# One program for a convolution block and the first FFN layer, with the block sums on GpSimd

**Profile.** One profiled execution on the slowest core, in us unless ns is written; L12 is line 12 of the kernel. 1 busy time (PEld: TensorE's weight loads), 2 busy tenths in 40 slices (PEclk: granted clock), 3 DMA queues, 4 the chain that ended last, 5 costly groups with the idle time before them and its releaser, 6 DMA issues. The chain is left out here.

```text
span 2348.5 us, 30065 instructions; the slowest of 8 cores (2290.6 to 2348.5 us)
## 1 busy us (share of the span) xinstructions
PE 2144.2 (91%) x11664; PEld 1132.0 (48%) x11664; DVE 1028.3 (44%) x1560; ACT 419.8 (18%) x736; POOL 133.6 (6%) x252
## 2 busy tenths in 40 slices
PE   2899999999999988989883999999999979799799
PEld 1665444444444437767661444444444434344344
DVE  6886353443534435999996444444420100100101
ACT  2442110111101006545550111111110000000000
POOL 0000000000000000001000000000000000000000
PEclk9999999999999999999996999999999989899899
DMA  7784321222212328334400654545465455544541
GB/s 199 202 216 106 70 43 39 54 41 54 41 33 53 59 54 131 68 80 92 83 19 19 107 80 73 81 73 81 73 147 95 95 107 81 112 90 86 116 77 63
DMA packets 104636, 199.22 MB, mean 85 GB/s; under 512 B 56880, under 2 KB 57008, under 8 KB 100528
## 3 DMA queue, kind: packets, MB, share of 16 engines
q0 software_dynamic: 33552, 119.59, 30.6%
q1 hardware_dynamic: 70944, 77.71, 11.6%
...
HBM read 266.51 MB, written 29.36 MB: 126 GB/s over the span
## 5 line engine op out<-in xcount | busy, mean ns | idle before, releaser
L816 PE MATMUL ps<-w,a 128*128 128x512 bf16 x2048 | 450.5, 383 | 49.0 <-DVE xr L859 49.0
L800 PE MATMUL ps<-xn_own,w 128*128 128x512 bf16 x2048 | 445.0, 379 | 9.3 <-PEq L494 9.3
L816 PEld LDWEIGHTS ps<-w,a 128*128 128x128 bf16 x2048 | 201.8, 99 | 297.1 <-issue 60.5
L800 PEld LDWEIGHTS ps<-xn_own,w 128*128 128x128 bf16 x2048 | 198.7, 97 | 255.6 <-issue 13.5
L323 PE MATMUL ps<-xn_halo,w 128*128 128x410 bf16 (+1 forms) x1280 | 224.5, 336 | 1.8 <-ACT xn_halo L467 1.8
L334 PE MATMUL ps<-xn_halo,w 128*128 128x512 bf16 x1024 | 223.7, 378 | 0.0
L859 DVE TENSOR_TENSOR xr<-ps,xr 128x512 f32<-128x512 f32 x32 | 22.0, 688 | 447.7 <-PE ps L825 447.7
L837 DVE TENSOR_SCALAR fw<-ps 128x512 f32<-128x512 f32 x128 | 88.5, 692 | 230.1 <-PE ps L800 230.1
L323 PEld LDWEIGHTS ps<-xn_halo,w 128*128 128x128 bf16 x1280 | 123.9, 97 | 101.1 <-issue 2.0
L429 DVE SCALAR_TENSOR_TENSOR kv<-ps,cons,kconv 128x512 bf16<-128x512 f32 x96 | 72.0, 750 | 224.2 <-PE ps L334 224.2
L598 PE MATMUL ps<-ssm,tab_f 128*128 128x256 bf16 x1024 | 129.8, 290 | 40.9 <-ACT X L622 29.6
...
## 6 DMA issues: line engine op xcount, KB each, us to landing
w<-w POOLq DMA_DIRECT2D x128, 512.0 KB, 5.6
...
```

Of the source, the lines that this page charges most:

```text
L800: mm = E.matmul(bank(j % 8), w[i % 4][:, 128 * h:128 * h + 128], xo[:, o:o + 512], start=(h == 0), stop=(h == 15))
L816: mm = E.matmul(bank(tc), a[:, 1024 * c + 128 * tc:1024 * c + 128 * tc + 128], w[i % 4][:, 512 * k:512 * k + 512], start=(c == 0), stop=False)
```

**Old kernel.**

| what | value |
|---|---|
| time, median of 3 runs | 2348.87 us (2344.79 to 2415.6) |
| the profiled execution's own time | 2350.06 us |
| span of the slowest core (core 6) in it | 2348.5 us |
| spans of all cores | 2290.6 to 2348.5 us |
| mean granted TensorE clock of the cores | 0.971 to 0.984 |
| TensorE busy, core 6 | 2144.2 us (91%) |
| VectorE busy, core 6 | 1028.3 us (44%) |
| ScalarE busy, core 6 | 419.8 us (18%) |
| GpSimd busy, core 6 (DMA issues alone) | 133.6 us (6%) |

**Task.**

```python
xn = _layernorm(x)
# attention part: a long convolution
q, k, v = (einsum('blh,eh->ble', xn, W) + b for W, b in ((Wq, bq), (Wk, bk), (Wv, bv)))   # then 'bel'
q = _dwconv(q, convq_w, convq_b)          # three taps, causal
k = _dwconv(k, convk_w, convk_b)
kv = k * v
y = irfft(rfft(kv, n=2*L) * rfft(ssm_kernel, n=2*L))[..., :L]
y = (y + kv * D_skip[None, :, None]) * q
attn = einsum('blh,eh->ble', y.transpose(0, 2, 1), Wo) + bo
# FFN part, on the same xn
h = einsum('bsd,fd->bsf', xn, W1)
a = gelu(clip(round(h / 0.1), -32768, 32767) * 0.1)
ffn = einsum('bsf,df->bsd', a, W2)
out = x + attn + ffn
```

**Modification.** The three blocks become one program for each engine, without barriers between them. Six tiles of the first FFN layer run ahead of the convolution, two more in each of its eight passes, and the others behind it, around the last inverse. The sums and differences of token blocks (sumdiff) move from VectorE to GpSimd, in that engine's order between the loads of the filter and of weights. To make room, the convolution's buffers shrink: X has four slots for five blocks of a pass, KH two for four, the sums two for three, the filter four for eight, and the rounding tile two for four. The steps of a pass are now made in the pass itself, not one pass later. The first kvt loads are issued while K and V are still being computed. In the last stage ScalarE issues the stores of the output, and SyncE only the loads of x.

```diff
-            for i in range(NG + 1):
-                if i < NG:
-                    sumdiff(i, 0)
-                if i >= 1:
-                    step(i - 1, 3)
-                if i < NG:
-                    sumdiff(i, 1)
-                    dfold(i)
-                if i >= 2:
-                    gate(i - 2)
-                if i >= 1:
-                    step(i - 1, 2)
-                if i < NG:
-                    sumdiff(i, 2)
-                if i >= 1:
-                    step(i - 1, 1)
-                if i < NG:
-                    sumdiff(i, 3)
-                if i >= 1:
-                    step(i - 1, 0)
-                    ch = combine(i - 1, ch)
-                if i < NG:
-                    sumdiff(i, 4)
-            gate(NG - 1)
...
-        X = [mem.at(f"X{i}", A + 61440 + 4096 * i, 2048) for i in range(5)]
-        KH = [mem.at(f"KH{i}", A + 81920 + 6144 * i, 3072) for i in range(4)]
...
+    k.fw = [mem.at(f"fw{i}", M + 10240 + 2048 * i, 512, F32) for i in range(2)]
+    k.ssm = [mem.at(f"ssm{i}", A + 45056 + 2048 * i, 1024) for i in range(4)]
+    k.sd = [[mem.at(f"sd{i}{j}", A + 69632 + 4096 * i + 2048 * j, 1024) for j in range(2)] for i in range(2)]
+    k.X = [mem.at(f"X{i}", A + 77824 + 4096 * i, 2048) for i in range(4)]
+    k.KH = [mem.at(f"KH{i}", A + 94208 + 6144 * i, 3072) for i in range(2)]
...
+PACKS = [(("k", 3), ("f", 0), ("f", 1)), (("k", 2), ("f", 2)), (("k", 1), ("f", 3)), (("k", 0), ("f", 4))]
+UPOS = {("k", 3): 0, ("f", 0): 1, ("f", 1): 2, ("k", 2): 3, ("f", 2): 4, ("k", 1): 5, ("f", 3): 6,
+        ("k", 0): 7, ("f", 4): 8}
+STEP_NEED = {3: 12, 2: 20, 1: 28, 0: 36}
+X_LAST = [1, 2, 3, 4, 4]
...
+    def kvt_load(n):
+        i, j = n // 6, n % 6
+        for h in range(2):
+            E.wait_ge(k.kv_st[h], 16 * (i + 1))
+        if n >= 8:
+            E.wait_ge(k.sd_ok, 5 * ((n - 8) // 6) + min((n - 8) % 6, 4) + 1)
+        E.dma_start(out=k.kvt[n % 8].rearrange("p (k c) -> p k c", k=4),
+                    in_=k.kv_sp[GC * i:GC * i + GC, P * j:P * j + P], transpose=True).then_inc(k.t_in[n % 8], 16)
...
+        if c == 3:
+            for n in range(5):
+                kvt_load(n)
...
+    for o in range(4, 32):
+        E.wait_ge(k.o_st[o % 4], 16 * (o // 4))
+        xr_load(o)
+        if o % 8 == 4 and 2 <= o // 8 + 1 < 4:
+            bo_load(o // 8 + 1)
...
+    def sumdiff(n):
+        i, c = n // 5, n % 5
+        a, b = 6 * i + c, 6 * i + c + 1
+        E.wait_ge(k.t_in[a % 8], 16 * (a // 8 + 1))
+        E.wait_ge(k.t_in[b % 8], 16 * (b // 8 + 1))
+        if n >= 2:
+            E.wait_ge(k.fb_mm, fb_count(n - 2))
+        E.tensor_add(k.sd[n % 2][0][:, :], k.kvt[a % 8][:, :], k.kvt[b % 8][:, :])
+        E.tensor_sub(k.sd[n % 2][1][:, :], k.kvt[a % 8][:, :], k.kvt[b % 8][:, :]).then_inc(k.sd_ok, 1)
...
+    sumdiff(0)
+    sumdiff(1)
+    for i in range(52, 55):
+        E.wait_ge(k.f_mm, 2 * (i - 51))
+        w_load(E, k, i)
+    for i in range(NG):
+        more = i + 1 < NG
+        sumdiff(5 * i + 2)
+        if more:
+            if i >= 1:
+                E.wait_ge(k.d_ok, i)
+            d_load(i + 1)
+            E.wait_ge(k.fb_mm, 36 * i + 4)
+            ssm_load(4 * i + 4)
+        sumdiff(5 * i + 3)
+        if more:
+            E.wait_ge(k.fb_mm, 36 * i + 16)
+            ssm_load(4 * i + 5)
+        sumdiff(5 * i + 4)
+        if more:
+            E.wait_ge(k.fb_mm, 36 * i + 24)
+            ssm_load(4 * i + 6)
+            sumdiff(5 * i + 5)
+        E.wait_ge(k.f_mm, 2 * (4 + i))
+        w_load(E, k, 55 + i)
+        if more:
+            E.wait_ge(k.fb_mm, 36 * i + 32)
+            ssm_load(4 * i + 7)
+            sumdiff(5 * i + 6)
...
+    for j in range(6):
+        ffn1(j)
+    E.wait_ge(k.tab_in, 32)
+    for i in range(NG):
+        unit(i, "k", 3)
+        unit(i, "f", 0)
+        ffn1(6 + 2 * i)
+        unit(i, "f", 1)
+        unit(i, "k", 2)
+        unit(i, "f", 2)
+        if i >= 1:
+            inverse(i - 1, 0)
+        unit(i, "k", 1)
+        unit(i, "f", 3)
+        ffn1(7 + 2 * i)
+        if i >= 1:
+            inverse(i - 1, 1)
+        unit(i, "k", 0)
+        unit(i, "f", 4)
+    for j in range(22, 28):
+        ffn1(j)
+    inverse(NG - 1, 0)
+    ffn1(28)
+    ffn1(29)
+    inverse(NG - 1, 1)
+    for j in range(30, 128):
+        ffn1(j)
...
+    for j in range(6):
+        rounding(j)
+    E.wait_ge(k.v_mm, 96)
+    for i in range(NG):
+        step(i, 3)
+        rounding(6 + 2 * i)
+        dfold(i)
+        step(i, 2)
+        if i >= 1:
+            gate(i - 1, 0)
+        step(i, 1)
+        rounding(7 + 2 * i)
+        if i >= 1:
+            gate(i - 1, 1)
+        step(i, 0)
+        combine(i)
+    for j in range(22, 28):
...
+    def evict(i, kind, x):
+        if kind == "k":
+            n = 4 * i + 3 - x
+            if n >= 2:
+                E.wait_ge(k.st_ok, n - 1)
+        else:
+            n = 5 * i + x - 4
+            if n >= 0:
+                E.wait_ge(k.st_ok, 4 * (n // 5) + X_LAST[n % 5])
...
+    for i in range(NG):
+        for u in PACKS[0] + PACKS[1]:
+            evict(i, *u)
+        gelu(6 + 2 * i)
+        for u in PACKS[2] + PACKS[3]:
+            evict(i, *u)
+        gelu(7 + 2 * i)
...
+    for o in range(32):
+        eo, tc = o // 8, o % 8
+        E.wait_ge(k.o_ok, o + 1)
+        E.dma_start(out=k.out[128 * tc:128 * tc + 128, 512 * eo:512 * eo + 512], in_=k.xr[o % 4][:, :]
+                    ).then_inc(k.o_st[o % 4], 16)
```

More of the change, by code:

```diff
@@ L129, in at @@
         return self.nc.alloc_sbuf_tensor_at(name, [128, cols], dt, offset=self.BASE + off)
+class K:
+    pass
 def build_nc():
@@ new lines, in build_nc @@
+    k.out = nc.dram_tensor("out", [NOWN, D], F32, kind="ExternalOutput").ap()
+    k.q_sp, k.kv_sp, k.y2_sp = scr("q_sp", (D, NOWN)), scr("kv_sp", (D, NKV)), scr("y2_sp", (D, NOWN))
+    mem = Mem(nc)
+    A, M, T = Mem.A, Mem.M, Mem.T
+    k.w = [mem.at(f"w{i}", Mem.W + 4096 * i, 2048) for i in range(4)]
+    k.xo = mem.at("xn_own", Mem.XO, 16 * 1026)
+    k.y2t = mem.at("y2t", Mem.XO, 16 * NOWN)
+    k.tabf, k.tabi = mem.at("tab_f", T, 4096), mem.at("tab_i", T + 8192, 4096)
+    k.wo = mem.at("wo_t", T, 8192)
@@ new lines, in build_nc @@
+    k.con = mem.at("cons", M, 288, F32)
+    k.st6, k.mv = mem.at("ln_st", M + 1152, 48, F32), mem.at("ln_mv", M + 1344, 4, F32)
+    k.ivs, k.rv = mem.at("ln_ivs", M + 1376, 4, F32), mem.at("ln_rv", M + 1408, 4, F32)
+    k.ident = mem.at("identb", M + 1472, 128)
+    k.xn = [mem.at(f"xnb{i}", M + 2048 + 4096 * i, 2048) for i in range(2)]
+    k.qpre = [mem.at(f"qpre{i}", M + 10240 + 2080 * i, 1026) for i in range(2)]
+    k.qy = [mem.at(f"qy{i}", M + 2048 + 2048 * i, 1024) for i in range(4)]
@@ L157, in build_nc @@
[L157 to L187, removed]
@@ L190, in qkv_block @@
[L190 to L220, removed]
@@ L224, in _ @@
         def _(E):
[L225 to L246, removed]
+            sync_program(E, k)
@@ L248, in _ @@
         @blk.gpsimd
         def _(E):
[L250 to L271, removed]
+            gpsimd_program(E, k)
         @blk.tensor
         def _(E):
[L275 to L286, removed]
@@ L339, in _ @@
+            tensor_program(E, k)
         @blk.vector
         def _(E):
[L341 to L348 removed]
@@ new lines, with ffn_bank, fb_count, sync_program @@
+X_LAST = [1, 2, 3, 4, 4]
+LATE_BANK = {22: 6, 23: 7, 24: 0, 25: 1, 26: 2, 27: 3, 28: 6, 29: 7, 30: 0, 31: 1}
+def ffn_bank(j):
+    if j < 6:
+        return j
+    if j < 22:
+        return 6 + j % 2
+    if j < 32:
+        return LATE_BANK[j]
+    return (j - 30) % 8
+def fb_count(n):
+    return 36 * (n // 5) + 4 * UPOS[("f", n % 5)] + 4
+def sync_program(E, k):
+    E.dma_start(out=k.con[:, 0:NCON], in_=k.con_d).then_inc(k.con_in, 16)
+    for n, t in enumerate(ORDER):
+        if n >= 3:
+            E.wait_ge(k.normed, n - 2)
+        E.dma_start(out=k.xt[n % 3][:, :], in_=k.x[128 * t:128 * t + 128, :]).then_inc(k.x_in[n % 3], 16)
+        if n >= 12:
+            c = n - 12
+            E.wait_ge(k.qc_ok, c + 1)
+            E.dma_start(out=k.q_sp[128 * c:128 * c + 128, :], in_=k.qcv[c % 2][:, :]).then_inc(k.q_st[c % 2], 16)
+    for c in range(13, 16):
+        E.wait_ge(k.qc_ok, c + 1)
+        E.dma_start(out=k.q_sp[128 * c:128 * c + 128, :], in_=k.qcv[c % 2][:, :]).then_inc(k.q_st[c % 2], 16)
+    def kvt_load(n):
[6 more added lines that the diff above has]
+                    in_=k.kv_sp[GC * i:GC * i + GC, P * j:P * j + P], transpose=True).then_inc(k.t_in[n % 8], 16)
+    def q_load(n):
+        E.dma_start(out=k.qy[n % 4][:, :], in_=k.q_sp[128 * n:128 * n + 128, :]).then_inc(k.q_in[n % 4], 16)
+    def y_store(n):
+        E.wait_ge(k.y_ok, 2 * n + 2)
+        E.dma_start(out=k.y2_sp[128 * n:128 * n + 128, :], in_=k.qy[n % 4][:, :]).then_inc(k.y_st[n % 4], 16)
+    for c in range(EC):
+        E.wait_ge(k.v_ev, 6 * (c + 1))
```

(335 more changed lines are left out.)

729 lines of the change are left out of this document (208 added, 521 removed).

**Outcome.** The edit saved 2.7% of the run time.

The changed kernel takes 2281.39 us in place of 2346.83 us: the ratio is 0.9731, with a 95% interval of 0.9694 to 0.9767. That is 65 us faster; 29 us had been forecast (2349 to 2320 us). All eight cores now end within 6 us of each other (2273.7 to 2279.9 us), where they lay 58 us apart.

The account below looks back on a forecast made before the run. TensorE was taken to bound the kernel, busy 2144 of 2348 us. The terms summed as 2349 - 51 - 25 + 48, about 2320 us, range 2240 to 2400 us, with chances 0.40 faster, 0.42 within 2%, 0.18 slower.

Parts of the forecast that it names:

- 51 us of gaps filled: Convolution entry (11.3 us), last inverse (30.6 us) and FFN start (9.3 us): FFN tiles fill these waits, about 51 us off.
- 25 us back from the output stage: Last stage, slowest core waiting 49.0 us for xr: stores and loads on two queues give some 25 us back.
- 48 us lost in the eight convolution passes: Loop of eight passes: GpSimd's sums delay VectorE, part is hidden, 6 us a pass lost, 48 us in all.
- the waits for X would stay: Convolution passes: of TensorE's 29.6 us waited for X nothing comes back; smaller X and KH rings allow about one step ahead.
- the sums at 6 us a pass: Each pass: ten GpSimd sums add 7 to 24 us, partly hidden by TensorE's extra tiles and VectorE's slack; 6 us lost.
- the 2.4 us: GpSimd's price for one sum, without a row: bounded at one to three and a half of VectorE's, 0.68 to 2.4 us.
- the rule: SBUF access: VectorE operations with two SBUF inputs and GpSimd operations reading SBUF exclude each other for a whole instruction.
- its lower end: Whole kernel: if the sums on GpSimd cost nothing, the time is nearer 2250 us.
- its way to the slower side: Passes: each sum takes 2.4 us and stops VectorE throughout, 24 us a pass, 7 hidden; 136 us lost, about 2408 us.

**Why the forecast had the right sign and less than half of the size.**

The forecast was 2320 us from 2349 us, made of three terms: 51 us of gaps filled, 25 us back from the output stage, 48 us lost in the eight convolution passes. The time came to 2281.4 us from 2346.8 us. Read from the slowest core, the three terms measured 51, 51 and 33 us. So 26 of the missing us lie in the output stage and 15 in the passes.

**The main cause of the gain is the output stores on a second queue.** Put alone into the kernel before, with ScalarE issuing them in place of SyncE, they brought it from 2345.8 to 2294.7 us; taken out of the changed kernel alone, they brought it back from 2281.3 to 2333.1 us (2302.6 to 2337.1 us). Either way about 51 us, of 65 us in all. The rest of the change gained more than that and lost most of it again to the sums on GpSimd, as told below.

**The step that failed is the output stage, put at 25 us where it gave 51 us.** The step took about half of the 49 us that the slowest core waits for the residual input, as a queue that two issuers would half relieve. It is a race at the end of each column block. With stores and loads on one queue, each store also waits behind a load that itself waits for an earlier store to land. On a slow core these delays add up, until the load of the next block's first tile, issued 24.2 us after the block's first store where the quickest core needed 18.8 us, comes just behind the 2 MB load of Wo and arrives 17 us after its issue. VectorE adds the bias to that tile before it makes the block's last sum, and TensorE waits for that sum. With the Wo load issued some 28 us later and nothing else changed, the kernel before took 2304.3 to 2312.0 us, and no core waited more than 11.1 us. A lost race costs 14 to 17 us, and the slowest core lost all three. Nothing in the trace spoke for half of the wait to stay on the slowest core: the quick core's 2.2 us, which had been looked at, was the size to forecast, and 3.5 us were left after the change. The profile held the sign of it: a longest wait of 17.4 us, next to a Wo load that takes 16.3 us to land. Some 45 of the 51 us are idle time of TensorE; the other 6 us are the same matmuls at a mean granted clock of 1.00 in place of 0.96.

**The gaps were right.** The waits at the entry to the convolution (11.3 us), for the last spectrum (30.6 us) and at the entry to the FFN (9.3 us) are all gone. Inverses in the passes now wait 7.9 us in six short waits, which is counted with the passes.

**The passes lose less than was forecast, by two errors that offset each other.** On the slowest core the convolution with the first FFN layer takes 849 us in place of 867 us; with 51 us of gaps filled that leaves 33 us lost, where 48 us had been forecast. The forecast held that the waits for X would stay, because the smaller rings (fewer buffers for X and KH) let TensorE run only a step ahead, and it priced the sums at 6 us a pass. With the sums moved back to VectorE and the rings as small as in the change, the kernel took 2194.4 us, and that stretch 767 us, 100 us less than before the change: the 51 us of gaps, 29 us less of waiting inside the passes, and 20 us of the same matmuls at a granted clock of 1.00 in place of 0.95. The last two the forecast had put at nothing. So everything but the sums, small rings and FFN tiles in the passes included, was a gain; which of these parts made it was not run apart. The sums on GpSimd took 82 us of it back, 87 us of the whole time, 11 us a pass in place of 6 us. That 33 us lie as near to 48 us as they do is luck: the loss was too small in the forecast, and a gain of 49 us was missing from it. With the sums left on VectorE the change is a gain of 6.5%, not 2.7%.

**How the sums cost it.** They take GpSimd 2.8 us on the mean in place of VectorE's 0.68 us, more than the 2.4 us at which the forecast had bounded them, and they hold VectorE up meanwhile. VectorE was busy 1109.7 us with the sums on GpSimd, and 1024.6 us with them on VectorE, 54.3 us of these for the sums. So the same other work took 139.5 us longer (1109.74 - 1024.59 + 54.33), 17 us a pass. With the sums on GpSimd a pass took 58.5 us, with them on VectorE 47.0 us. That GpSimd's work itself does it is shown by the changed kernel with each sum cut to 32 of its 1024 columns: GpSimd still issues them all, VectorE's additions take 1.22 us again in place of 1.41 us, and the two runs took 2180.6 and 2212.2 us. The timeline of the changed kernel shows a hold-up in one place (start, us, instruction):

```profile
1013.04 0.56 POOL L354 DMA_DIRECT2D ssm<-ssm  x1
1013.23 4.68 DVE L753 COPY z<-S 1x256 bf16<-1x256 bf16 x1
1013.62 2.13 POOL L366 TENSOR_TENSOR sd<-kvt,kvt 128x1024 bf16<-128x1024 bf16 x1
...
1015.71 2.12 POOL L367 TENSOR_TENSOR sd<-kvt,kvt 128x1024 bf16<-128x1024 bf16 x1
...
1017.84 0.21 DVE L754 COPY z<-S 1x256 bf16<-1x256 bf16 x1
```

A copy of one row, 0.21 us otherwise, ends when GpSimd's two sums end, 4.68 us after its start. It began while GpSimd was issuing a load, 0.39 us ahead of the first sum; what held it in that time is open. The first rounding, which reads PSUM, was not stretched: it took 690 ns with the sums on GpSimd and 689 ns with them on VectorE. The second, on SBUF alone, went from 427 to 527 ns on the mean of all 128 tiles, most of which had no sum beside them.

SBUF — State Buffer in the Trainium skill (Who interferes with whom) says that a VectorE operation with two SBUF inputs, or in a mode that takes both ports, and a GpSimd operation that reads SBUF shut each other out for a whole instruction. The trace agrees that they hold each other up, with the 4.68 us above and the unstretched 690 ns, and shows a copy held through two sums in a row. The forecast had named the rule and then taken 6 us a pass for what cost 11 us.

The way from there to TensorE is seen in the same pass. ScalarE has the GELU of an FFN tile in its order ahead of the next evictions, the GELU waits for VectorE's rounding, and the rounding stands behind the stretched step:

```profile
987.83 3.66 PE L540 MATMUL ps<-sd,tab_f 128*128 128x256 bf16 x32
...
990.73 4.27 DVE L735 TENSOR_TENSOR S<-S,pt 128x2048 bf16<-128x2048 bf16 x2
...
997.89 0.63 ACT L864 ACTIVATE a<-fw 128x512 bf16<-128x512 f32 x1 [5.73 <-DVE fw L707]
...
999.63 6.30 PE L540 MATMUL ps<-sd,tab_f 128*128 128x256 bf16 x32 [4.65 <-ACT KH L884]
```

All 16 of TensorE's waits for an eviction (65.4 us) stand right behind such a GELU. A ScalarE order with the GELU behind the evictions was not run; it might have hidden part of the price.

**The clock added to it.** In 30 us stretches of the passes the mean granted clock was 0.83 to 1.00 with the sums on GpSimd, where TensorE paused for want of evictions, and 1.00 in nearly all with the sums on VectorE. The lines above show what it does: right behind a wait of 4.65 us, 32 matmuls took 6.30 us that took 3.66 us before it, and over them the mean granted clock was 0.57, so mostly the lower level of 1.2 GHz (stretch, length, TensorE busy, granted clock, DMA share, GB/s):

```profile
999.60:1006.00 6.40, 6.37 (x34) 0.57 0.80 202
```

Of the 82 us by which that part of the program differs, 60 us are waits and 22 us are the same matmuls running slower. The forecast had no term for that. A run that holds the clock alone was not made.

Two more slips of the forecast changed nothing: its lower end, nearer 2250 us if the sums cost nothing, does not follow from its own terms, which give 2273 us; and its way to the slower side had each sum stop VectorE for 24 us a pass with 7 us hidden, where 17 us a pass came on VectorE and 11 us on the time.
